# First-layer gated scan, and two small feed-forwards, as chunk pipelines in a four-layer decoder kernel

## The edit

In the gated scan the loop over chunks is unrolled and its stages overlap: TensorE projects block 0 of chunk c, then makes the output product of chunk c-1, projects block 1, turns chunk c+1, and projects blocks 2 and 3. Each projection becomes three passes on float32r operands: weights and tokens are split into a high part (a copy to float32r, ScalarE) and a low part (the difference, VectorE), and high x high, low x high and high x low are added in PSUM. The weights come in four column blocks. The mean squares come from the layer norm's variances for all tokens at once; normalising and scaling by the mean square is one operation, and x + layernorm(x) moves from GpSimd to ScalarE. GpSimd copies the scan's carry between chunks. All blocks use PSUM banks 0 to 3 for k, u, i, o; turning uses 4 and 5, the output 6 and 7.

```diff
+    HB, NB = H // P, NC // B
+    PASSES = ((0, 0), (1, 0), (0, 1))
+    f32 = lambda t: t.bitcast(F32)
...
+        raw, wo = sb("w_raw", [P, KD, 4, H]), sb("wo", [P, HB, D])
+        ws = [sb(f"w_{n}", [P, KD, 4, H], F32R) for n in ("hi", "lo")]
+        zs = [sb(f"zT_{n}", [P, 2, KD, CH], F32R) for n in ("hi", "lo")]
...
+        fills = [(f"t{k}_{c}", 4 + k) for c in range(NC) for k in range(KD)] + [(f"y{b}_{c}", 6 + b) for c in range(NC) for b in range(2)]
+        fills += [(f"{n}{f}_{c}", i) for c in range(NC) for f in range(HB) for i, n in enumerate("kiuo")]
+        bk = Banks(g, fills)
...
+                for f in range(HB):
+                    cols = slice(f * P, (f + 1) * P)
+                    load(sp, raw[:, :, 0, cols], rows(W_K)[:, :, cols], block_in[f])
+                    for k in range(KD):
+                        load(sp, raw[:, k, 1:4, cols], rows(W_ugg)[:, k, :].rearrange("p (n h) -> p n h", n=3)[:, :, cols], block_in[f])
+                    if f == 0:
...
+                for c in range(NC):
+                    for f in range(HB):
+                        if c:
+                            pool.wait_ge(*scanned.at(0, nth(c - 1, f)))
+                        if c % NB:
+                            pool.tensor_copy(carry[:, f:f + 1], sc[:, f, CH - 1:CH]).then_inc(seeded.sem, 1)
+                            pool.tensor_copy(keep[:, f, 0:1], keep[:, f, CH:CH + 1]).then_inc(seeded.sem, 1)
...
+                def turn_tokens(c):
+                    pe.wait_ge(*z_made.at(0, c + 1))
+                    for k in range(KD):
+                        pe.wait_ge(*bk.free(f"t{k}_{c}", 0))
+                        for j in range(TC):
+                            ins = pe.transpose(g.bk(4 + k)[:, j * P:(j + 1) * P], xn[:, c % 2, j, k * P:(k + 1) * P], g.ident[:])
+                        ins.then_inc(bk.fill(f"t{k}_{c}"), 1)
+
+                def project(c, f):
+                    if c == 0:
+                        pe.wait_ge(*w_lo.at(0, f + 1))
+                    if f == 0:
+                        for k in range(KD):
+                            pe.wait_ge(*bk.read(f"t{k}_{c}", 0))
+                    for n in "kiuo":
+                        name = f"{n}{f}_{c}"
+                        pe.wait_ge(*bk.free(name, 0))
+                        for k in range(KD):
+                            for p, (sw, sz) in enumerate(PASSES):
+                                ins = pe.matmul(g.bk(bk.bank[name]), ws[sw][:, k, KIND[n], f * P:(f + 1) * P], zs[sz][:, c % 2, k, :],
+                                                start=k == 0 and p == 0, stop=k == KD - 1 and p == len(PASSES) - 1)
+                        ins.then_inc(bk.fill(name), 1)
+
+                def output(c):
+                    for b in range(2):
+                        pe.wait_ge(*bk.free(f"y{b}_{c}", 0))
+                        for j in (2 * b, 2 * b + 1):
+                            for f in range(HB):
+                                if j == 0:
+                                    pe.wait_ge(*gated.at(0, nth(c, f)))
+                                ins = pe.matmul(g.bk(6 + b)[:, j % 2 * D:(j % 2 + 1) * D], yT[:, c % 2, f, j * P:(j + 1) * P], wo[:, f, :],
+                                                start=f == 0, stop=f == HB - 1)
+                        ins.then_inc(bk.fill(f"y{b}_{c}"), 1)
+
+                turn_tokens(0)
+                for c in range(NC):
+                    project(c, 0)
+                    if c == 1:
+                        pe.wait_ge(*wo_in.at(0, 16))
+                    if c:
+                        output(c - 1)
+                    project(c, 1)
+                    if c + 1 < NC:
+                        turn_tokens(c + 1)
+                    project(c, 2)
+                    project(c, 3)
+                output(NC - 1)
...
+                def high_weights(f):
+                    act.wait_ge(*block_in[f].at(0, 48))
+                    act.activation(block_of(ws[0], f), block_of(raw, f), ACT.Copy).then_inc(w_hi.sem, 1)
...
+                def high_tokens(c):
+                    for k in range(KD):
+                        act.wait_ge(*bk.full(f"t{k}_{c}", 0))
+                        act.activation(zs[0][:, c % 2, k, :], g.bk(4 + k), ACT.Copy, scale=gain[:, k:k + 1]).then_inc(z_hi.sem, 1)
...
+                def grow_rows(c):
+                    act.wait_ge(*z_made.at(0, c + 1))
+                    for t in range(TC * c, TC * (c + 1)):
+                        ins = act.activation(g.x[:, t, :], g.x[:, t, :], ACT.Identity, scale=grow[:, t:t + 1], bias=shift[:, t:t + 1])
+                    ins.then_inc(grown.sem, 1)
...
+                high_weights(0)
+                ln_stats_scalar(g, act, NT, spread, rooted)
+                act.wait_ge(*squared.at(0, 1))
+                act.activation(rn[:], ms[:], ACT.Sqrt, scale=1.0 / D).then_inc(ms_rooted.sem, 1)
+                high_weights(1)
...
+                high_tokens(0)
+                high_weights(2)
+                high_weights(3)
+                act.wait_ge(*scales_made.at(0, 1))
...
+                            name = f"{n}{f}_{c}"
+                            act.wait_ge(*bk.full(name, 0))
+                            if n == "k":
+                                act.wait_ge(*seeded.at(0, 2 * nth(c, f)))
+                            if n == "i" and c:
+                                act.wait_ge(*bk.read(f"u{f}_{c - 1}", 0))
+                            if n == "o" and c:
+                                act.wait_ge(*gated.at(0, nth(c - 1, f)))
                             act.activation(dst, g.bk(bk.bank[name]), ACT.Sigmoid).then_inc(bk.release(name), 1)
+                        if f == 0:
+                            grow_rows(c)
+                        if f == 1 and c + 1 < NC:
+                            high_tokens(c + 1)
 
...
+                def low_weights(f):
+                    dve.wait_ge(*w_hi.at(0, f + 1))
+                    dve.tensor_tensor(block_of(ws[1], f), block_of(raw, f), f32(block_of(ws[0], f)), ALU.subtract).then_inc(w_lo.sem, 1)
+
+                def low_tokens(c):
+                    for k in range(KD):
+                        dve.wait_ge(*z_hi.at(0, KD * c + k + 1))
+                        dve.scalar_tensor_tensor(zs[1][:, c % 2, k, :], g.bk(4 + k), gain[:, k:k + 1], f32(zs[0][:, c % 2, k, :]), ALU.mult, ALU.subtract)\
+                            .then_inc(bk.release(f"t{k}_{c}"), 1)
...
+                    for j in range(TC):
+                        t = TC * c + j
+                        ins = dve.tensor_scalar(xn[:, c % 2, j, :], g.x[:, t, :], g.mean[:, t:t + 1], rn[:, t:t + 1], ALU.subtract, ALU.mult)
+                    ins.then_inc(z_made.sem, 1)
...
+                def gates(c, f):
+                    dve.wait_ge(*bk.full(f"u{f}_{c}", 0))
+                    dve.wait_ge(*bk.read(f"i{f}_{c}", 0))
+                    dve.tensor_tensor(u[:, f, :], g.bk(bk.bank[f"u{f}_{c}"]), gi[:, f, :], ALU.mult).then_inc(bk.release(f"u{f}_{c}"), 1)
+                    dve.wait_ge(*bk.read(f"u{f}_{c}", 0))
...
+                    link(dve.scalar_tensor_tensor(u[:, f, :], keep[:, f, 1:CH + 1], 1.0, u[:, f, :], ALU.subtract, ALU.mult))
+                    dve.wait_ge(*seeded.at(0, 2 * nth(c, f)))
+                    dve.tensor_tensor_scan(sc[:, f, :], keep[:, f, 0:CH], u[:, f, :], carry[:, f:f + 1], ALU.mult, ALU.subtract).then_inc(scanned.sem, 1)
+                    dve.wait_ge(*scanned.at(0, nth(c, f)))
...
+                    dve.tensor_tensor(yT[:, c % 2, f, :], sc[:, f, :], go[:, f, :], ALU.mult).then_inc(gated.sem, 1)
...
+                def added(c):
+                    dve.wait_ge(*grown.at(0, c + 1))
+                    for b in range(2):
+                        dve.wait_ge(*bk.full(f"y{b}_{c}", 0))
+                        xt = g.x[:, TC * c + 2 * b:TC * c + 2 * b + 2, :].rearrange("p t d -> p (t d)")
+                        dve.tensor_tensor(xt, xt, g.bk(6 + b), ALU.add).then_inc(bk.release(f"y{b}_{c}"), 1)
...
+
+                link(dve.tensor_tensor(ms[:], g.bt[:, 1, :], g.rstd[:], ALU.mult))
+                dve.tensor_tensor(ms[:], ms[:], g.rstd[:], ALU.mult).then_inc(squared.sem, 1)
+                dve.tensor_scalar(grow[:], g.rstd[:], 1.0, None, ALU.add)
+                dve.scalar_tensor_tensor(shift[:], g.mean[:], -1.0, g.rstd[:], ALU.mult, ALU.mult).then_inc(scales_made.sem, 1)
+                dve.wait_ge(*ms_rooted.at(0, 1))
+                link(dve.tensor_scalar(rn[:], rn[:], 1e-8, None, ALU.add))
+                link(dve.reciprocal(rn[:], rn[:]))
+                dve.tensor_tensor(rn[:], rn[:], g.rstd[:], ALU.mult).then_inc(squared.sem, 1)
+                dve.wait_ge(*squared.at(0, 2))
+                normalised(0)
+                dve.wait_ge(*small_in.at(0, 32))
                 dve.tensor_tensor(gain[:], rs[:], sps[:], ALU.mult).then_inc(gain_made.sem, 1)
+                low_weights(0)
...
+                low_tokens(0)
+                low_weights(1)
```

(254 more changed lines are left out.)

155 lines of the change are left out of this document (50 added, 105 removed).

## The computation

```python
# layer 0, gated scan, on x = layernorm(x)
norm = jnp.linalg.norm(x, axis=-1, keepdims=True) * D ** (-0.5)
xn = rms_scale * x / (norm + EPS) * split_scale
K = jax.nn.sigmoid(xn @ W_K)                               # 256 x 512
u, g_in, g_out = jnp.split(xn @ W_ugg, 3, axis=-1)         # 256 x 1536
u = u * jax.nn.sigmoid(g_in) * (1.0 - K)
g_out = jax.nn.sigmoid(g_out)
Kshift = jnp.concatenate([jnp.zeros_like(K[:, :1]), K[:, :-1]], axis=1)
_, outputs = jax.lax.associative_scan(_combine, (Kshift, u), axis=1)
y = outputs * g_out @ W_out
return y + residual                                        # x + (y + layernorm(x)) follows
# layer 2, feed-forward: softmax gate over 8 experts, low-rank parts of rank 16
gate = jax.nn.softmax(xt @ gate_w.T, axis=-1)
base = xt @ weight.T
t = jnp.einsum('nh,erh->ner', xt, lora_U)
lora = jnp.einsum('ne,eor,ner->no', gate, lora_V, t)
out = base + scaling * lora
# layer 3, feed-forward
return jnp.einsum('bsi,oi->bso', x, jnp.sign(weight))
```

## Baseline

| | |
|---|---|
| time, median of 3 | 3686.51 us (3674.39 to 3691.47) |
| profiled execution, its own time | 3691.43 us |
| its span in the trace | 3689.4 us |
| TensorE busy | 3116.8 us, 84% of the span |
| VectorE busy | 1856.5 us, 50% |
| ScalarE busy | 1345.1 us, 36% |
| GpSimd busy | 1142.4 us, 31% |
| mean granted TensorE clock | 0.902 of full speed |

### Profiler output for the unedited kernel

One profiled execution on the slowest core, in us unless ns is written; L12 is line 12 of the kernel. 1 busy time (PEld: TensorE's weight loads), 2 busy tenths in 40 slices (PEclk: granted clock), 3 DMA queues, 4 the chain that ended last, 5 costly groups with the idle time before them and its releaser, 6 DMA issues. The chain is left out here.

```text
span 3689.4 us, 47172 instructions
## 1 busy us (share of the span) xinstructions
PE 3116.8 (84%) x17330; PEld 1949.8 (53%) x17330; DVE 1856.5 (50%) x3060; ACT 1345.1 (36%) x2260; POOL 1142.4 (31%) x964
## 2 busy tenths in 40 slices
PE   5769999999999979999986929996867666898786
PEld 3444555545545458788844626764645543343354
DVE  3365666555666653242287521112568456556574
ACT  2223444444444443333243523332324233334452
POOL 0015666665666620000053331112323021011230
PEclk9879999999999989999988959997988776669987
DMA  3010000000000011111000071222010000000000
GB/s 109 0 48 1 1 1 1 1 1 1 1 1 1 1 36 52 52 41 52 14 14 32 1 258 27 34 33 47 2 31 1 6 9 2 1 1 1 10 18 26
DMA packets 110937, 89.27 MB, mean 24 GB/s; under 512 B 20459, under 2 KB 104197, under 8 KB 110725
## 3 DMA queue, kind: packets, MB, share of 16 engines
q1 hardware_dynamic: 101509, 75.73, 6.9%
q0 software_dynamic: 7152, 8.55, 1.3%
q10 hardware_dynamic: 2064, 2.10, 0.2%
HBM read 68.33 MB, written 18.94 MB: 24 GB/s over the span
## 5 line engine op out<-in xcount | busy, mean ns | idle before, releaser
L684 POOL TENSOR_TENSOR acc<-acc,pf 128x512 f32<-128x512 f32 (+1 forms) x448 | 564.1, 1281 | 254.2 <-ACT pf L811 254.0
L868 DVE TENSOR_REDUCE mxa<-ps 128x1 f32<-128x512 f32 x512 | 327.3, 681 | 229.1 <-PE ps L730 227.2
L811 ACT ACTIVATE pf<-ps 128x512 f32<-128x512 f32 x512 | 278.0, 595 | 318.7 <-PE ps L705 293.9
L718 PE MATMUL ps<-pf,v 128*64 128x512 f32 (+1 forms) x1152 | 311.0, 618 | 0.0
L3374 DVE TENSOR_REDUCE mx<-ps 128x2 f32<-128x1024 f32 (+1 forms) x192 | 184.0, 958 | 159.4 <-PE ps L3268 118.4
L3362 ACT ACTIVATE pT<-ps 128x1024 f32<-128x1024 f32 (+1 forms) x192 | 153.2, 811 | 222.3 <-PE ps L3280 221.8
L1678 POOL TENSOR_TENSOR e<-e,sm 128x1232 f32<-128x1232 f32 x48 | 107.9, 2249 | 228.7 <-DVE sm L1933 228.7
L730 PE MATMUL ps<-kH,qH 64*128 64x512 f32 x512 | 158.0, 443 | 23.9 <-DVE mc L876 18.5
L1065 POOL TENSOR_TENSOR x<-x,ys 128x256 f32<-128x256 f32 x16 | 11.9, 742 | 508.3 <-DVE ys L1270 508.3
L3264 PE MATMUL ps<-kT,qT 64*128 64x512 f32 (+2 forms) x384 | 102.1, 529 | 65.5 <-DVE mx L3374 58.9
L1736 PE MATMUL ps<-ident,e 128*77 128x128 f32 x768 | 123.9, 313 | 25.8 <-ACT pT L1843 24.6
(11 more groups left out here) (521 smaller groups left out, 7134.9 us busy)
## 6 DMA issues: line engine op xcount, KB each, us to landing
w_raw<-in_c_h SPq DMA_DIRECT2D x32, 512.0 KB, 3.9
w1a<-in_f_w SPq DMA_DIRECT2D x8, 1024.0 KB
w2a<-in_f_w SPq DMA_DIRECT2D x8, 1024.0 KB
moe_rows<-pad SPq DMA_DIRECT2D x1, 5167.5 KB, 20.1
xs<-moe_rows SPq DMA_DIRECT2D x39, 132.5 KB, 2.1
w_raw<-in_c_w SPq DMA_DIRECT2D x32, 128.0 KB, 2.3
x<-in_x SPq DMA_DIRECT2D x1, 2048.0 KB, 8.2
moe_acc<-x ACTq DMA_DIRECT2D x1, 2048.0 KB
```

The costliest lines, as they stand in the source:

```text
L684: pool.tensor_tensor(now[0:r, :], now[0:r, :], pf[0:r, n % RING, a, :], ALU.add).then_inc(added.sem, 1)
L718: ins = pe.matmul(g.bk(3)[SIDE[a], :], v[0:r, u // 2 % 2, t, u % 2 * P + a * HD:u % 2 * P + (a + 1) * HD], pf[0:r, n % RING, a, :], start= ...
L811: act.activation(pf[0:r, n % RING, a, :], g.bk(bk.bank[f"s{n}_{a}"])[0:r, :], ACT.Exp, bias=bias)\
L868: dve.tensor_reduce(mxa[:, q % 2, half, a, j:j + 1], g.bk(4 + a), AXX, ALU.max).then_inc(bk.release(f"m{q}_{i}_{a}"), 1)
```

## On the chip

The kernel now needs 3.4% less time.

The kernel after takes 3553.61 us, median of 4 executions (3549.91 to 3561.40), beside 3680.45 us before, median of 4 (3674.14 to 3691.47): a ratio of 0.9655 with a 95% interval of 0.9622 to 0.9688, or 126.8 us less. The profiled execution took 3551.87 us with a span of 3550.0 us; TensorE is busy 3040.7 us of it (86%), at a mean granted clock of 0.918.

The account below looks back on a forecast made before the run. In the three changed stages, TensorE plus the serial hand-overs around it was taken as the bound. Savings of 60 + 28 + 16 = 104 us off 3686.5 gave 3582 us, range 3560 to 3615.

Parts of the forecast that it names:

- The two feed-forwards: Layer 2's and the last feed-forward: about 56 us and 35 us after the change, savings of 28 and 16 us.
- The term that was mis-sized: the scan: Gated scan, the first stage: from 206.9 us to about 147 us, a saving of 60 us.
- The mechanism: Gated scan: projections take 21.7 us a chunk in three passes; turning and output of neighbouring chunks fill the gaps.
- the estimates around the passes: Gated scan: a chunk about 31 us, four 124; plus 15 before the first projection, 4 after the last, 4 of stalls.
- the scatter of the yardstick: Whole kernel: savings of 104 us were subtracted from 3686.5 us before, with no term for scatter of that time.
- The rival: Whole program: denser TensorE work lowers the granted clock from 0.90 by 0.03, about 3690 us; within 0.5% given 0.03.

## Review

### Why the prediction was right in kind and too small in size

**The main cause.** The kernel is faster because three stages, in each of which TensorE used to stand idle between chunks, now leave it idle far less and need less of its time: 206.9 to 135.1 us, 84.2 to 54.5 and 51.7 to 36.1, 117.1 us in sum. About 63 us of that are idle time of TensorE (37.3, 17.6 and 7.9) and 54 its busy time (34.5, 12.1 and 7.8). In the scan three float32r passes in place of one float32 product account for 22.9 us of the busy time; in the feed-forwards the same 208 and 96 products are shorter at a higher granted clock, which no run takes apart further. With the scan exchanged alone the kernel took 72.0 us less, with the two feed-forwards alone 43.4 us less, 115.4 together.

**The two feed-forwards were right, in part by luck.** The forecast said 28 and 16 us, from a TensorE that becomes nearly continuous at a better clock; the traces show 29.7 and 15.6, with granted clocks of 0.70 and 0.74 rising to 0.81 and 0.86. In layer 2 the totals agree better than their terms. Forecast were 11 us before the start, 40 for the chunks and 4 of drain (55 together, put down as 56); measured were 11.3 to the first product after the turning, 42.6 to the last, one wait of 3.76 us among them, and 0.7. In the last feed-forward 12, 19 and 4 us came out as 12.0, 21.0 and 3.1, and TensorE there still waits 1.81 us for each of the last two chunks.

**The term that was mis-sized: the scan, 60 us forecast and 71.8 measured.** The mechanism held. The projections were expected to take 21.7 us a chunk in three passes and the other products to fill the gaps. With float32 products in the same pipeline the stage took 158.2 us, so the passes are worth 23.1. What failed were the estimates around the passes. A chunk was put at about 31 us, with turning at the 2.0 us that it took at the lower clock; without gaps it takes 1.0 us, and a chunk 29.6. To four chunks 23 us were added, 15 before the first projection, 4 after the last and 4 of stalls. Measured were 13.7 us before the first projection, a single wait of 0.89 us after that, and 1.0 us after the last output product. So 147 us became 135: the scan makes 11.8 of the 13.1 us by which the three stages beat the forecast.

The Trainium skill, page "FP8 and Floating Point Precision", section "TensorE Precision Notes", states that a true float32 product makes four passes through the array. The traces nearly agree: a float32 product takes two records 0.43 us apart, 0.86 us or 3.8 times the 0.226 us of one float32r pass, and with float32 products TensorE was busy 22.9 us more over 128 products, 0.18 us for each.

**Where the scan's 71.8 us came from.** Three parts were measured apart. In the old loop alone, taking the mean squares from the layer norm's variances saved 20.4 us: the old chain of normalising, squares, root and second scaling kept TensorE waiting 7.3 us in each later chunk, and 2.4 remained. Going back from the new stage, the passes were worth 23.1 us, and TensorE's interleaved order only 12.6: with the chunks one after another, each lost 0.89 us at the gates and 1.83 us at the copies, because the tokens were still normalised ahead. The remaining 15.7 us (71.8 - 20.4 - 23.1 - 12.6) were not separated. These parts were measured in different surroundings, so this remainder is a difference and not a measurement. It lies between the old loop with the new mean squares (186.5 us) and the new stage with its chunks one after another (147.7 us). Between these, beyond the 22.9 us of the passes, TensorE's idle time falls by 9.8 us, above all by the 2.4 us ahead of each later chunk's turning, and its busy time by 6.0. So the rows point at the early normalising and at the clock. The stage's granted clock was 0.92 before and 1.00 after. In the old loop it stood at 0.50 from 72 to 80 us, in and after the wait for the normalised tokens, and at 1.00 from 82 us on:

```profile
75.86 1.97 PE L263 MATMUL ps<-ident,xn 128*128 128x128 f32 x8 [7.28 <-DVE xn L408]
78.71 3.56 PE L362 MATMUL ps<-zT,wk 128*128 128x512 f32 x4 [0.89 <-DVE zT L411]
82.11 2.31 PE L362 MATMUL ps<-zT,wu 128*128 128x512 f32 x5
```

The turning took 1.97 us in place of 1.0, and the first four records start 0.85 us apart in place of 0.43: about 2.6 us of this chunk, an estimate from these rows.

**The larger part of the miss lies outside the three stages.** Of the 28 us between the forecast of 3582 us and the measured 3553.61 the stages make 13.1. The other 15 come from a step that the forecast put at nothing, the scatter of the yardstick: it subtracted 104 us from 3686.51 us, the median of three executions. With the stages' 117.1 us it would have said 3569, inside its range. Four executions gave a median of 3680.45, seven others 3671.39, between 3664.78 and 3693.50. Against the first figure the kernel after is 132.9 us faster, of which the three stages explain 117.1. The untouched attention between the two feed-forwards shows where such a difference can sit: 654.0 us in one trace, 632.4 in the other, and 633.1 us in a run that kept both old feed-forwards, so the new ones are not needed for it. What set the clock in each execution stays open.

**The rival was wrong in sign.** Denser TensorE work was to lower the granted clock of the whole program from 0.90 to 0.87 and give the gain back. The four executions after show 0.915 to 0.919, seven executions before 0.901 to 0.910: it rose a little, and within the changed stages it rose clearly.

### What to carry to other kernels

Look first at what stands between two chunks on the engine that ends the work: here a short chain on other engines, repeated for every chunk, cost 20.4 us and could be computed once from statistics that were already there, more than reordering the main engine gained (12.6 us). Once the chunk has no gaps, its time is the engine's own: the estimate here needed hardly any allowance for stalls (0.89 us in place of 4), and every pass saved counted in full (23.1 us of the stage for 22.9 us of TensorE). Before a difference of some 10 us is explained, look at the scatter of the kernel before: a stage that nobody touched differed here by 21.6 us between two traces.

### What the runs showed of the hardware

The clock of a stage that no kernel changed came out differently from one execution to the next. Some 100 us into the stretch between the two feed-forwards the granted clock falls to 0.50, the lower of TensorE's two levels (1.2 GHz; from 3085 to 3150 us in the kernel before). Then it moves between both, and in one trace it stayed unsteady about 90 us longer than in two others (0.68 against 1.00 and 0.98 over the same 90 us). Seven executions of the kernel before spread over 28.7 us, the shortest at a mean granted clock of 0.910, the longest at 0.901. What decides when the clock stays up was not settled.

The Trainium skill, page "TensorE: Matmul & The Clock Gate", section "What's actually happening", found this clock at two levels only in the kernels measured there, and lets the count of slow matmuls at a kernel's start vary from run to run. The traces agree: the scan's first products start 0.42 us apart and the later ones 0.23 us apart, with no third spacing that lasts, and 7 products came at the slow one in the kernel after, 13 in the run with the chunks one after another, though both issue the same products up to there.
